# Masked cross-attention with values projected ahead: order of reciprocals, divisions and operand products across batches

### What does this kernel compute?

```python
def _L1_xattn_ref(q, k, v, mask, w_q, b_q, w_k, b_k, w_v, b_v, w_o, b_o):
    qh = _split_heads(q @ w_q + b_q)
    kh = _split_heads(k @ w_k + b_k)
    vh = _split_heads(v @ w_v + b_v)
    scores = jnp.einsum('bhqd,bhkd->bhqk', qh, kh) / jnp.sqrt(D_K)
    scores = jnp.where(mask, NEG, scores)
    attn = jax.nn.softmax(scores, axis=-1)
    out = jnp.einsum('bhqk,bhkd->bhqd', attn, vh)
    out = out.transpose(0, 2, 1, 3).reshape(q.shape[0], -1, D_MODEL)
    return out @ w_o + b_o

x = x + _L1_xattn_ref(_layernorm(x, axis=-1), ctx_1024, ctx_1024, mask, ...)
```

### Which lines change?

Nothing is computed in another way; the instructions are put in another order, and one transpose goes to another bank.

- DVE: reciprocals(b, 1) comes one step later, behind maxima(b+1, 0); maxima(b+1, 1) comes ahead of reciprocals(b+1, 0). own_rows stands at the end of its step, and own_blocks at the end of the next one.
- POOL: last_column(b) and normalised(b, 1) stand in step b, ahead of normalised(b+1, 0); the operands are made three batches ahead instead of two, behind them.
- PE: scores(b+1, 1) comes ahead of averages(b-1). last_turned stands at the end of its step, and waits for the copy out of bank 4, which it now uses in place of bank 5; last_added stands in the next step, between scores and transposes.
- SP and the loops: a second step stands ahead of the loop (b = 1), and the loop runs over j = 2 to 9, so that a turn with its two steps lies within one round; one load and the indices of the others are shifted to suit.

```diff
@@ d_sp
+            sp.wait_ge(sem("d_pv"), 1)
+            d_load(sp, 4, 0)
             with sp.Fori(0, LOOPS) as r:
-                for j in range(8):
+                for j in range(1, 9):
                     sp.wait_ge(sem("d_pv"), r * 8 + j + 1)
                     d_load(sp, r * 8 + j + 4, j)
-                    if j % 4 == 3:
-                        sp.wait_ge(sem("d_last"), r * 2 + j // 4 + 1)
-                        d_load_last(sp, r * 2 + j // 4 + 2, j // 4)
-            for j in range(4):
+                    if j % 4 == 0:
+                        sp.wait_ge(sem("d_last"), r * 2 + j // 4)
+                        d_load_last(sp, r * 2 + j // 4 + 1, j // 4 - 1)
+            for j in range(1, 4):
@@ every_batch (and the same loop in d_pe)
             step(0, 0, 0, 7, True)
+            step(1, 1, 0, 7, False)
             with eng.Fori(0, LOOPS) as r:
-                for j in range(1, 9):
+                for j in range(2, 10):
                     step(r * 8 + j, j, r * 2, 7, False)
-            for j in range(1, 8):
+            for j in range(2, 8):
                 step(LOOPS * 8 + j, j, LOOPS * 2, 7 - j, False)
@@ d_pool
-            def batch(b, j):
-                normalised(b, j, 0)
-                normalised(b, j, 1)
-                last_column(b, j)
-
             def step(b, j, tb, left, first):
-                if left > 1:
-                    pool.wait_ge(sem("d_s"), b * 2 + 2)
-                    operands(b + 2, j + 2)
-                if left > 0:
-                    batch(b + 1, j + 1)
+                last_column(b, j)
+                normalised(b, j, 1)
+                if left > 0:
+                    normalised(b + 1, j + 1, 0)
+                if left > 2:
+                    pool.wait_ge(sem("d_s"), b * 2 + 4)
+                    operands(b + 3, j + 3)
 
             operands(0, 0)
             operands(1, 1)
-            batch(0, 0)
+            normalised(0, 0, 0)
+            pool.wait_ge(sem("d_s"), 2)
+            operands(2, 2)
@@ d_pe
             def last_turned(b, t):
-                pe.wait_ge(sem("d_pl"), b + 1)
-                pe.transpose(bank[5][0:16, 0:P], d_pl[t], ident).then_inc(sem("d_plt"), 1)
+                pe.wait_ge(sem("d_pTv"), b + 1)
+                pe.wait_ge(sem("d_pl"), b)
+                pe.transpose(bank[4][0:16, 0:P], d_pl[t], ident).then_inc(sem("d_plt"), 1)
@@
                 if left > 0:
                     scores(n, jn, tb, 0)
+                if j in (5, 9):
+                    last_added(tb + j // 4 - 1, j // 4 - 1, turn)
                 transposed(b, j, 0, first)
+                if left > 0:
+                    scores(n, jn, tb, 1)
                 if not first:
                     averages(b - 1, j - 1, tb)
-                if ends:
-                    last_turned(b - 1, j // 4 - 1)
-                if left > 0:
-                    scores(n, jn, tb, 1)
-                if ends:
-                    last_added(tb + j // 4 - 1, j // 4 - 1, tb // 2 if isinstance(tb, int) else turn_of[0])
                 transposed(b, j, 1, first)
+                if j in (4, 8):
+                    last_turned(b, j // 4 - 1)
@@ d_dve
                 if left > 0:
                     maxima(b + 1, j + 1, 0)
+                reciprocals(b, j, 1)
                 out_of_bank_4(b, j)
+                if left > 0:
+                    maxima(b + 1, j + 1, 1)
+                    reciprocals(b + 1, j + 1, 0)
                 if j in (4, 8):
                     own_rows(tb + j // 4 - 1)
-                if left > 0:
-                    reciprocals(b + 1, j + 1, 0)
-                    maxima(b + 1, j + 1, 1)
-                    reciprocals(b + 1, j + 1, 1)
-                if j in (4, 8):
+                if j in (5, 9):
                     own_blocks(tb + j // 4 - 1, j // 4 - 1)
```

More of the change, by code:

```diff
@@ L1112, in last_column, with step @@
                     .then_inc(sem("d_pl"), 1)
-            def batch(b, j):
-                normalised(b, j, 0)
+            def step(b, j, tb, left, first):
+                last_column(b, j)
                 normalised(b, j, 1)
-                last_column(b, j)
-            def step(b, j, tb, left, first):
-                if left > 1:
-                    pool.wait_ge(sem("d_s"), b * 2 + 2)
-                    operands(b + 2, j + 2)
                 if left > 0:
-                    batch(b + 1, j + 1)
+                    normalised(b + 1, j + 1, 0)
+                if left > 2:
+                    pool.wait_ge(sem("d_s"), b * 2 + 4)
+                    operands(b + 3, j + 3)
             operands(0, 0)
             operands(1, 1)
-            batch(0, 0)
+            normalised(0, 0, 0)
+            pool.wait_ge(sem("d_s"), 2)
+            operands(2, 2)
             every_batch(pool, step)
@@ L1187, in step @@
                 n, jn = b + 1, j + 1
-                ends = j in (4, 8)
+                turn = LOOPS if isinstance(tb, int) else turn_of[0]
                 if left > 0:
                     scores(n, jn, tb, 0)
+                if j in (5, 9):
+                    last_added(tb + j // 4 - 1, j // 4 - 1, turn)
                 transposed(b, j, 0, first)
+                if left > 0:
+                    scores(n, jn, tb, 1)
                 if not first:
                     averages(b - 1, j - 1, tb)
-                if ends:
-                    last_turned(b - 1, j // 4 - 1)
-                if left > 0:
-                    scores(n, jn, tb, 1)
-                if ends:
-                    last_added(tb + j // 4 - 1, j // 4 - 1, tb // 2 if isinstance(tb, int) else turn_of[0])
                 transposed(b, j, 1, first)
+                if j in (4, 8):
+                    last_turned(b, j // 4 - 1)
             turn_of = [0]
@@ L1205, in d_pe @@
             step(0, 0, 0, 7, True)
+            step(1, 1, 0, 7, False)
             with pe.Fori(0, LOOPS) as r:
                 turn_of[0] = r
-                for j in range(1, 9):
+                for j in range(2, 10):
                     step(r * 8 + j, j, r * 2, 7, False)
-            for j in range(1, 8):
+            for j in range(2, 8):
                 step(LOOPS * 8 + j, j, LOOPS * 2, 7 - j, False)
             averages(B - 1, 7, NT - 2)
-            last_turned(B - 1, 1)
+            pe.wait_ge(sem("d_pl"), B)
+            pe.transpose(bank[4][0:16, 0:P], d_pl[1], ident).then_inc(sem("d_plt"), 1)
             last_added(NT - 1, 1, NT // 2 - 1)
@@ L1285, in own_rows @@
                 dve.tensor_tensor(d_plm.rearrange("p (b n) -> p b n", b=4),
-                                  bank[5][0:16, 0:P].unsqueeze(1).broadcast_to([16, 4, P]),
+                                  bank[4][0:16, 0:P].unsqueeze(1).broadcast_to([16, 4, P]),
                                   const("ownrow")[0:16, :].unsqueeze(2).broadcast_to([16, 4, P]), ALU.mult)\
@@ L1318, in d_dve @@
             reciprocals(0, 0, 0)
-            reciprocals(0, 0, 1)
             every_batch(dve, step)
```

### What did one profiled run look like?

One profiled execution on the slowest core, in us unless ns is written; L12 is line 12 of the kernel. 1 busy time (PEld: TensorE's weight loads), 2 busy tenths in 40 slices (PEclk: granted clock), 3 DMA queues, 4 the chain that ended last, 5 costly groups with the idle time before them and its releaser, 6 DMA issues.

```text
span 1066.9 us, 17300 instructions
## 1 busy us (share of the span) xinstructions
PE 763.8 (72%) x5978; PEld 466.8 (44%) x5987; DVE 650.1 (61%) x1361; ACT 474.7 (44%) x1049; POOL 405.7 (38%) x476
## 2 busy tenths in 40 slices
PE   5976577776767547878888887748998766433895
PEld 3653132334545534444444444422332356323785
DVE  4345999988534685666666666563444698931342
ACT  3757665623456546565656556312334322210110
POOL 3005366642000016776767676310000132334553
PEclk8998799998798788999999999869998856756998
DMA  9624920007497301333333323100001200015883
GB/s 268 229 98 111 241 79 1 0 1 237 125 278 209 128 1 31 93 94 98 89 90 104 89 90 91 30 0 0 21 10 38 71 3 2 1 40 190 289 284 111
DMA packets 64758, 105.76 MB, mean 99 GB/s; under 512 B 7914, under 2 KB 47980, under 8 KB 64448
## 3 DMA queue, kind: packets, MB, share of 16 engines
q1 hardware_dynamic: 59888, 83.79, 26.9%
q0 software_dynamic: 4816, 21.26, 5.7%
HBM read 72.35 MB, written 33.14 MB: 99 GB/s over the span
## 4 chain that ended last, share of the span: by engine, by line
PE 25%; DVE 23%; ACT 12%; issue 10%; DMA 5%; POOL 2%; SPq 1%; another core or an unknown queue 0%; DVEq 0%; POOLq 0%; ACTq 0%
ACT arena L1234 8%; DVE arena L1268 7%; PE psum L1434 6%; DMA arena<-sorted 3%; PE psum L1792 3%; PE psum L546 3%; DVE arena L1659 2%; PE psum L1454 1%; DVE ln_st L210 1%; PE psum L550 1%; DMA keys<-ring 1%; PE psum L1802 1%; POOL sorted L1741 1%; DVE arena L1665 1%; PE psum L1495 1%
## 5 line engine op out<-in xcount | busy, mean ns | idle before, releaser
L1234 ACT ACTIVATE arena<-psum,arena 128x257 f32<-128x257 f32 x256 | 119.1, 471 | 107.4 <-DVE arena L1268 107.4
L1104 POOL TENSOR_TENSOR arena<-arena 128x512 f32<-128x512 f32 x128 | 133.0, 1039 | 79.4 <-DVE arena L1275 78.5
L227 POOL TENSOR_TENSOR ln_rstd<-ln_var,neg_half 128x4 f32<-128x4 f32 x32 | 32.5, 1014 | 256.8 <-DVE ln_var L215 256.8
L1146 PE MATMUL psum<-ring,arena 64*128 64x257 f32 x512 | 91.5, 435 | 15.3 <-ACT arena L1234 12.0
L600 POOL TENSOR_TENSOR arena<-arena 128x1024 f32<-128x1024 f32 x32 | 75.5, 2359 | 55.8 <-DVE arena L769 35.1
L1156 PE MATMUL psum<-constants,arena 128*128 128x128 f32 x512 | 84.9, 289 | 14.9 <-POOL arena L1104 13.3
L1268 DVE TENSOR_REDUCE arena<-psum 128x2 f32<-128x514 f32 x128 | 87.9, 687 | 4.2 <-PE psum L1146 3.5
L1421 POOL TENSOR_TENSOR arena<-arena 128x1024 f32<-128x1024 f32 (+3 forms) x16 | 19.3, 1208 | 179.6 <-DVE arena L1665 179.6
L1156 PEld LDWEIGHTS psum<-constants,arena 128*128 128x128 f32 x512 | 54.3, 142 | 68.0 <-POOL arena L1104 34.7
L1275 DVE RECIPROCAL arena<-arena 128x2 f32<-128x2 f32 x128 | 20.9, 163 | 92.9 <-ACT arena L1234 92.9
L769 DVE TENSOR_TENSOR_SCAN arena<-arena,psum 128x1024 f32<-128x1024 f32 x32 | 73.1, 2285 | 2.8
(11 more groups left out here) (287 smaller groups left out, 1684.7 us busy)
## 6 DMA issues: line engine op xcount, KB each, us to landing
ring<-keys SPq DMA_DIRECT2D x64, 386.0 KB, 3.0
arena<-in_ctxT SPq DMA_DIRECT2D x16, 516.0 KB, 5.0
keys<-ring SPq DMA_DIRECT2D x16, 516.0 KB, 9.6
ring<-in_ctxT SPq DMA_DIRECT2D x16, 516.0 KB, 4.5
keys<-ring SPq DMA_DIRECT2D x64, 129.0 KB, 3.7
keys<-ring SPq DMA_DIRECT2D x8, 512.0 KB, 5.0
keys<-v_tok SPq DMA_DIRECT2D x8, 512.0 KB, 4.8
sorted<-blank SPq DMA_DIRECT2D x1, 2967.0 KB, 11.6
```

The costliest lines, as they stand in the source:

```text
L1104: pool.tensor_tensor(d_p[j % 2][:, cs, 0:KB * P], d_p[j % 2][:, cs, 0:KB * P], d_rs[j % 2][:, cs].unsqueeze(2).broadcast_to([P, 2, KB * P] ...
L1146: ins = pe.matmul(bank[2 * half + i][:, 0:K2], d_qb[j % 2][rows, half * P:(half + 1) * P], d_keys[j % 4][rows, half * K2P:half * K2P + K2] ...
L1234: ins = act.activation(d_p[j % 2][:, c, 0:K2], bank[c][:, 0:K2], ACT.Exp, bias=d_nmax[j % 2][:, c:c + 1], accum_out=d_sum[j % 2][:, c:c + 1])
```

### What were the times without the change?

| | us |
|---|---|
| median of three runs (1071.67 to 1076.23) | 1074.73 |
| profiled execution, its own time | 1068.77 |
| its span | 1066.9 |
| PE busy | 763.8 |
| DVE busy | 650.1 |
| ACT busy | 474.7 |
| POOL busy | 405.7 |

### What was expected?

The prediction took DVE and ACT waiting for each other by turns as the bound. Gains of 20.2 (plain batches), 2.1 (turns) and 0.5 (ends) made 22.8 us: 1074.7 to 1051.9, range 1043 to 1062.

### What happened to the run time?

New time over old: 0.9735, so faster.

The changed kernel takes 1044.93 us in the median of four runs (1041.16 to 1051.78), the kernel before 1074.44 (1071.67 to 1076.23). The ratio is 0.9735, with a 95% interval of 0.968 to 0.979. The forecast was 1051.9 us, a gain of 22.8 us, with a range of 1043 to 1062; the result lies near its low end. The gain measured is 29.5 us between the medians and 24.5 us between the profiled executions (1068.77 and 1044.23).

The account below looks back on a forecast made before the run.

Parts of the forecast that it names:

- The ring of maxima, exponentials and reciprocals: Cross-attention stage before: DVE and ACT wait for each other by turns, 3.77 to 3.78 us a batch.
- The new ring: Plain batch: half 1's reciprocals, last column, division, transposes, then half 0's scores, maxima, back to reciprocals; 3.45 us against 3.78.
- the second ring: Plain batch: half 0's reciprocals, division, transposes, then half 1's scores, maxima, back to half 0's reciprocals; 3.29 us, shorter.
- The turn as a whole: Every fourth batch, last_turned, own_rows, last_added, own_blocks: extra cost 1.83 us instead of 1.97; 15 turns gain 2.1.
- Ends: Front: nothing counted, plus and minus 1 us; back, from copy of batch 62: 10.40 becomes 9.9, gain 0.5.
- The split brings little: Turn spread over two steps: little gain, since DVE's 1.87 us still precede a maximum and last_added's 1.05 a transpose.
- The cost is nothing: POOL's operand products made three batches ahead: no cost, same count of products, due two steps later.
- rival 1: Longer hops in the same ring, waits falling just in time: 0.15 us a batch more gives back 9.3, 1061 us; 16%.
- rival 2: Nothing changes: hops sum to 3.78, 0.33 more than the rows give, swapping equal rings; about 1074 us; 7%.
- rival 3: Ring looser than thought, PE's work decides: 22 us more gain, about 1030 us; 5%.
- rival 4: DVE's half 1 reciprocals held until POOL's division ends: batch up to 4.49 us, 1119 us at worst; 3%.
- The key ring: SP's key loads: 4.4 us available, 3.0 needed, 5.5 at worst; a worst load costs 1.1 us once.

Follow-up runs that it names:

- DVE's order alone: Kernel before with only DVE's new order, PE and POOL keeping the old: ratio 0.9941, stage 277.7 us, four batches 16.90.
- two edits at two of its places: Changed kernel with the last column behind half 1's division (ratio 0.9684), or with half 1's reciprocals ahead of the next batch's half 0 maxima (0.9693).
- turn in one step: Changed kernel with last_turned, last_added, own_rows and own_blocks put back into one step, bank 5 again: ratio 0.9914, stage 267.5 us.
- the last of the experiments: Kernel with all orders opened, plus POOL's operand products moved between the divisions of half 1 and half 0: ratio 0.9498, median 1021.18 us.
- own_blocks split: Changed kernel with the first operation of own_blocks moved ahead of the copy out of bank 4: ratio 0.9697, four batches 14.77 us.
- that and the last column behind: Changed kernel with own_blocks split and POOL's last column moved behind the division of half 1: ratio 0.9647, four batches 14.31 us.
- all orders opened: Changed kernel with own_blocks split, DVE's half 1 reciprocals first and bank 4 copy last, PE's both scores first: ratio 0.9654, four batches 14.31 us.

### Why was the prediction right, and where it was not?

- **What bounded the kernel.** The ring of maxima, exponentials and reciprocals was the bound: its hops add up to the 3.78 us of a batch, and with it broken DVE's wait for the exponentials has gone from the list and the stage went down by 25.6 us with nearly the same busy times. This rests on the rows of before; no run opens that ring without closing another, as DVE's order alone runs into 3.85.
- **The new ring.** Forecast 3.45 us a batch, measured 3.43. Five of its six hops are within 0.01 of their rows of before, and the sixth, L to N1, is the 0.16 that was taken without a row. That it is this ring is shown by two edits at two of its places, both with 3.27 to 3.28, the length given for the second ring (3.29).
- **The turn as a whole.** Forecast 1.83, measured 1.74. The term that was off in every turn is T1 to LT (0.50, not 0.60); OR to LA was 0.81 instead of 0.74 in every other turn, and gave a third of that back in the mean.
- **Ends.** Forecast 0.5 us gained from the copy of batch 62 to the end; that stretch went from 10.40 to 9.88 us (654.18 to 664.06).
- **The sum.** 62 batches at 0.02 and 15 turns at 0.09 make 2.6 of the 2.8 us by which the stage gained more than forecast (25.6 against 22.8). The other 3.9 us between the medians have no counterpart in the stage and lie within the spread of the runs; no term of the sum stands for them.
- **"The split brings little".** This step failed, though it changed nothing in the sum. I compared the split turn with the turn of the old order, 1.97. In the new order, a turn in one step costs 2.33 by itself, and mostly a fall of the clock on top. The run with the turn put back lost 15.6 us of the stage's 25.6.
- **"The cost is nothing" for the operands three batches ahead.** True of the cost, but the step looked at it as an option. The kernel without it and without POOL's new order has a ring of 3.85 over the products, so by that walk the lead is a condition of the gain.
- **Longer hops (rival 1), nothing changes (rival 2).** No hop grew by falling just in time; L to N1 is 0.16.
- **PE's work as the bound (rival 3).** Not in this kernel. By the prediction's 3.09 a batch, four batches of PE's work and the turn's own 0.20 (LT) and 1.05 (LA) are 13.6 us. The 3.09 took A at 0.63 without a row; after, A takes 0.58 (527.41 to 527.99), which makes 13.4. Only the last of the experiments, at 13.72, comes near, and its plain batches of 2.98 and 2.99 are POOL's work, given as 3.06.
- **R1 held by POOL (rival 4).** Not seen. R1 at 534.12 starts 0.61 behind M0, the plain follow-on of DVE. R0 at 535.38 falls in the midst of the divisions that start at 534.51, and takes 0.15.
- **The key ring.** No wait of S0 for a load stands among the waits after. Three of the other kernels have one each, of 0.5 us (turn in one step), 0.70 (own_blocks split) and 0.91 (that and the last column behind). The prediction had put the worst load at 1.1 us, once.

### What carries over to other kernels?

Where two engines wait for each other by turns, write down each engine's order, follow one item round until it comes back, and add start-to-start hops from the trace; the longest closed walk, over one batch or two, is the time of a batch, as long as no engine's own work is more. Breaking it exposes the next one, so every order that is moved has to be checked against all others: here DVE's part alone gained nothing in the stage, and DVE's and PE's without POOL's and the split turn lost 9 us. And a short instruction standing in front of the one that is waited for costs its follow-on time in every round, so it goes behind.

### What I had not expected of the hardware

TensorE's clock fell though the engine had not been idle for as much as a microsecond: 0.85 us between two of its instructions, and the granted clock of the stretches behind it was 0.70, 0.50 and 0.95. It did so behind 10 of 15 turns of the kernel with the turn in one step, and in none of the changed kernel's stretches of 17 us between 420 and 658, nor in those of the kernel before. Such gaps are not the whole of it: with all orders opened it fell once to 0.57 (578 to 582), where the longest idle time of PE in the 8 us before was 0.52 us. In the kernel with the turn in one step, each fall added about 0.5 us to four batches (16.55 against 16.05); in the kernel with DVE's order alone, 1.4 and 1.3 us.
